# Self attention: the head products get two PSUM banks in turn, the small jobs between the tiles share one

## The edit

Bank 7 goes from the jobs to the head products. The products of even heads gather in bank 5 and those of odd heads in bank 7, so that a head's first product waits for the copy of the head before last. All jobs use bank 6: each waits until the job just before it has been read. The two semaphores `job_ps` and `job_read` of the two banks become one each, and the counts of the schedule are single numbers in place of pairs. The order of the instructions on each engine, the list of jobs and what is computed stay as they were. The core of the diff:

```diff
     def __init__(self, listed, used, keep=lambda kind, n: True):
-        self.slot, self.of, self.used = {}, {}, list(used)
-        for i, (slot, kind, n) in enumerate(listed):
+        self.slot, self.of, self.used = {}, {}, used
+        for slot, kind, n in listed:
             if keep(kind, n):
-                self.used[i % 2] = self.used[i % 2] + 1
-                self.of[kind, n] = self.slot[slot] = (kind, n, i % 2, self.used[i % 2])
+                self.used = self.used + 1
+                self.of[kind, n] = self.slot[slot] = (kind, n, self.used)
...
-        DIFF, ACC = bank[4], bank[5]
-        JOB = bank[6:8]
+        DIFF, ACC, JOB = bank[4], (bank[5], bank[7]), bank[6]
...
-        job_ps = [sem("job_ps0"), sem("job_ps1")]
-        job_read = [sem("job_read0"), sem("job_read1")]
+        job_ps, job_read = sem("job_ps"), sem("job_read")
...
             def self_job(job, jobs, n, par):
-                kind, i, k, count = job
-                o = JOB[k]
+                kind, i, count = job
+                o = JOB
...
                 elif kind == "head":
-                    pe.wait_ge(acc_ready, 1 + at(n, H, i + 1))
+                    pe.wait_ge(acc_ready, 2 + at(n, H, i + 1))
...
-                pe.wait_ge(job_read[k], count)
+                pe.wait_ge(job_read, count)
...
             def self_values(T, b, par, t):
                 h, kb = t // NB, t % NB
                 if kb == 0:
                     pe.wait_ge(acc_ready, at(b, H, h + 1))
...
-                    last = nc.tensor.matmul(ACC[64 * half:64 * half + 64], v1[:, par, kb, h],
+                    last = nc.tensor.matmul(ACC[h % 2][64 * half:64 * half + 64], v1[:, par, kb, h],
...
             def head_products(b, h):
                 act.wait_ge(pv_done, NB + at(b, TILES, (h + 1) * NB))
-                nc.scalar.activation(acc[:, h % 2], ACC[:], ACT.Copy).then_inc(acc_ready, 1)
+                nc.scalar.activation(acc[:, h % 2], ACC[h % 2], ACT.Copy).then_inc(acc_ready, 1)
...
-            nc.vector.nop().then_inc(acc_ready, 1)
+            nc.vector.nop().then_inc(acc_ready, 2)
```

More of the change, by code:

```diff
@@ L133, in schedule @@
 def schedule():
-    ahead = Jobs(SELF_AHEAD, (0, 0))
+    ahead = Jobs(SELF_AHEAD, 0)
     second = Jobs(SELF_AHEAD, ahead.used, lambda kind, n: kind in AFTER_NEXT)
     first = Jobs(SELF_JOBS, second.used, lambda kind, n: (kind, n) not in BEFORE)
-    each = len(SELF_JOBS) // 2
+    each = len(SELF_JOBS)
     def middle(b):
-        return Jobs(SELF_JOBS, [u + (b - 1) * each for u in first.used])
+        return Jobs(SELF_JOBS, first.used + (b - 1) * each)
     sixth = Jobs(SELF_JOBS, middle(B - 3).used, lambda kind, n: kind not in AFTER_NEXT)
@@ L329, in spread_norms @@
             def spread_norms(n, jobs):
-                k, count = jobs.of["ss", 1][2:]
-                sp.wait_ge(job_read[k], 1 + count)
+                sp.wait_ge(job_read, 1 + jobs.of["ss", 1][2])
                 for j in range(4):
@@ L509, in self_job @@
             def self_job(job, jobs, n, par):
-                kind, i, k, count = job
-                o = JOB[k]
+                kind, i, count = job
+                o = JOB
                 def made(what, m):
-                    pe.wait_ge(job_read[jobs.of[what, m][2]], 1 + jobs.of[what, m][3])
+                    pe.wait_ge(job_read, 1 + jobs.of[what, m][2])
                 if kind == "xT" and i == 0:
@@ L550, in self_job @@
                                                     start=(c == 0), stop=(c == KC - 1))
-                last.then_inc(job_ps[k], 1)
+                last.then_inc(job_ps, 1)
             def difference(T, par, t):
@@ L609, in _ @@
             for kind, n in (("v", 0), ("v", 1)):
-                pe.wait_ge(job_read[ahead.of[kind, n][2]], 1 + ahead.of[kind, n][3])
+                pe.wait_ge(job_read, 1 + ahead.of[kind, n][2])
             pe.wait_ge(heads_ready, 128)
@@ L852, in _ @@
         def _(act):
-            for k in range(2):
-                nc.scalar.nop().then_inc(job_read[k], 1)
+            nc.scalar.nop().then_inc(job_read, 1)
             nc.scalar.nop().then_inc(exp_done, FREE)
@@ L886, in evacuate_job @@
             def evacuate_job(job, par):
-                kind, i, k, count = job
-                act.wait_ge(job_ps[k], count)
+                kind, i, count = job
+                act.wait_ge(job_ps, count)
                 if kind == "xT":
-                    ins = nc.scalar.activation(xnT[:, i], JOB[k], ACT.Copy)
+                    ins = nc.scalar.activation(xnT[:, i], JOB, ACT.Copy)
                 elif kind == "v":
                     ins = nc.scalar.activation(v1[:, par, 2 * i:2 * i + 2, :, 0:VD],
-                                               JOB[k].rearrange("p (k h d) -> p k h d", k=2, h=H), ACT.Copy)
+                                               JOB.rearrange("p (k h d) -> p k h d", k=2, h=H), ACT.Copy)
                 else:
-                    ins = nc.scalar.activation(yT[:, i], JOB[k], ACT.Identity, scale=sub[:])
-                ins.then_inc(job_read[k], 1)
+                    ins = nc.scalar.activation(yT[:, i], JOB, ACT.Identity, scale=sub[:])
+                ins.then_inc(job_read, 1)
             def square(job):
-                kind, i, k, count = job
+                kind, i, count = job
                 j = 2 * "qk".index(kind) + i
-                act.wait_ge(job_read[k], 1 + count)
+                act.wait_ge(job_read, 1 + count)
                 nc.scalar.activation(sq[:, j], raw[:, j], ACT.Square).then_inc(sq_ready, 1)
@@ L1330, in evacuate_job @@
             def evacuate_job(job, n, par):
-                kind, i, k, count = job
-                dve.wait_ge(job_ps[k], count)
+                kind, i, count = job
+                dve.wait_ge(job_ps, count)
                 if kind in ("q", "k"):
@@ L1335, in evacuate_job @@
                     dve.wait_ge(parts_ready, 1 + at(n, 4, 0))
-                    vec.tensor_scalar(raw[:, j], JOB[k], -FLT_MAX, FLT_MAX, ALU.max, ALU.min).then_inc(job_read[k], 1)
+                    vec.tensor_scalar(raw[:, j], JOB, -FLT_MAX, FLT_MAX, ALU.max, ALU.min).then_inc(job_read, 1)
                 elif kind == "ss":
@@ L1341, in evacuate_job @@
                         dve.wait_ge(norm_written, at(n, 64, 0))
-                    vec.tensor_scalar(norm[r], JOB[k][r], COS_EPS ** 2, HAT ** -2, ALU.max, ALU.mult
-                                      ).then_inc(job_read[k], 1)
+                    vec.tensor_scalar(norm[r], JOB[r], COS_EPS ** 2, HAT ** -2, ALU.max, ALU.mult
+                                      ).then_inc(job_read, 1)
                 elif kind == "head":
-                    finish_head(i, JOB[k], job_read[k], count, par)
+                    finish_head(i, JOB, job_read, count, par)
                 else:
@@ L1348, in evacuate_job @@
                     xb = xs[:, bass.ds(n, 1), 2 * i:2 * i + 2].rearrange("p o t d -> p (o t d)")
-                    vec.tensor_tensor(xb, JOB[k], xb, ALU.add).then_inc(job_read[k], 1)
+                    vec.tensor_tensor(xb, JOB, xb, ALU.add).then_inc(job_read, 1)
             def finish_head(h, o, read, count, par):
@@ L1528, in _ @@
                 evacuate_job(job, B - 1, 1)
-            for k in range(2):
-                dve.wait_ge(job_read[k], 1 + behind.used[k])
+            dve.wait_ge(job_read, 1 + behind.used)
             new_turn()
```

## The program it belongs to

```python
# q, k, v of shape (b, H=8, n=512, ...), DH = 16; q and k in two halves
L1 = einsum('bhnd,bhmd->bhnm', l2norm(q1), l2norm(k1)) * cos_scale
L2 = einsum('bhnd,bhmd->bhnm', l2norm(q2), l2norm(k2)) * cos_scale
G  = tanh(delta_gain * (L1 - L2))
A1 = softmax(L1 + G, axis=-1)
A2 = softmax(L2 - G, axis=-1)
y  = einsum('bhnm,bhmd->bhnd', A1 - lambda_full * A2, v)
y  = y * rsqrt(mean(y * y, axis=-1) + RMS_EPS) * subln_weight * (1 - LAMBDA_INIT)
x  = x + (y.reshape(b, n, 256) @ Wo.T + bo)
```

## Where the time went without the edit

| what | value |
|---|---|
| time, median of 3 runs | 1836.08 us (1834.8 to 1837.88) |
| the profiled execution | 1840.55 us, span 1838.7 us |
| PE busy | 1558.2 us (85%) |
| DVE busy | 1069.2 us (58%) |
| ACT busy | 882.3 us (48%) |
| 200 to 780 us (580 us of the span, self attention nearly all of it): PE / DVE / ACT busy | 513.02 / 431.75 / 408.44 us |
| granted TensorE clock in that stretch | 0.96 of full speed |

### Profiler output for the unedited kernel

The page is one execution under the profiler, slowest core; times in us unless marked ns, Lnnn a source line. Parts: engine busy times, 40 slices in busy tenths (PEclk is TensorE's granted clock), DMA queues, the critical chain, the costliest instruction groups (busy, mean ns, idle before and its releaser), DMA issues.

```text
span 1838.7 us, 23434 instructions
## 1 busy us (share of the span) xinstructions
PE 1558.2 (85%) x6688; PEld 675.0 (37%) x6688; DVE 1069.2 (58%) x2107; ACT 882.3 (48%) x1157; POOL 463.4 (25%) x755
## 2 busy tenths in 40 slices
PE   3379898989999989558888988888899788899999
PEld 1122233233323223222333433333343355566766
DVE  3057777787777777437777777777778110112120
ACT  1157777677777877213545455554555300122221
POOL 2431606052341500173243342514411000000000
PEclk9689999999999999766989889999999989999999
DMA  3233122140303130033332323333231256400000
GB/s 144 63 66 75 53 52 77 29 99 25 77 28 75 37 66 1 34 108 108 102 97 79 90 75 96 94 98 97 52 96 30 59 130 155 115 12 23 17 17 23
DMA packets 99817, 127.51 MB, mean 69 GB/s; under 512 B 9328, under 2 KB 85808, under 8 KB 98448
## 3 DMA queue, kind: packets, MB, share of 16 engines
q1 hardware_dynamic: 95248, 117.26, 23.4%
q10 hardware_dynamic: 4480, 9.18, 2.0%
HBM read 91.41 MB, written 35.00 MB: 69 GB/s over the span
## 4 chain that ended last, share of the span: by engine, by line
PE 65%; DVE 12%; issue 7%; ACT 5%; DMA 4%; POOL 4%; SPq 2%; ACTq 0%; DVEq 0%; POOLq 0%
PE psum L566 10%; PE psum L670 6%; PE psum L837 6%; PE psum L828 6%; PE psum L696 6%; PE psum L682 5%; DVE SS L1326 4%; PE psum L660 3%; PE psum L537 3%; PE psum L549 3%; PE psum L647 2%; PE psum L556 2%; PE psum L579 2%; PE psum L778 2%; DVE mx L1425 2%
## 5 line engine op out<-in xcount | busy, mean ns | idle before, releaser
L1326 DVE SCALAR_TENSOR_TENSOR SS<-psum,cs,G 128x512 f32<-128x512 f32 x512 | 357.2, 744 | 160.6 <-ACT G L878 157.8
L1425 DVE TENSOR_REDUCE mx<-psum 128x1 f32<-128x512 f32 x512 | 334.7, 688 | 117.2 <-PE psum L670 113.2
L958 ACT ACTIVATE PP<-psum 128x1024 f32<-128x1024 f32 x256 | 259.7, 1021 | 218.2 <-PE psum L682 201.5
L566 PE MATMUL psum<-PP,v 128*64 128x512 f32 x1024 | 281.6, 629 | 46.1 <-ACT acc L908 42.4
L884 ACT ACTIVATE PP<-SS 128x1024 f32<-128x1024 f32 x256 | 269.2, 1051 | 34.5 <-DVE SS L1326 34.5
L878 ACT ACTIVATE G<-psum,cs 128x512 f32<-128x512 f32 x256 | 175.8, 687 | 144.9 <-PE psum L556 140.8
L670 PE MATMUL psum<-heads 96*128 96x512 bf16 x512 | 195.3, 415 | 56.7 <-DVE mx L1425 53.6
L682 PE MATMUL psum<-heads 99*128 99x512 bf16 x508 | 162.2, 404 | 13.2 <-issue 11.4
L696 PE MATMUL psum<-PP,vx 128*32 128x512 f32 x1024 | 143.0, 632 | 5.2 <-ACT PP L958 5.2
L670 PEld LDWEIGHTS psum<-heads 96*128 96x128 bf16 x512 | 51.4, 101 | 243.4 <-DVE mx L1425 194.4
L1384 DVE TENSOR_TENSOR xs<-psum,xs 128x512 f32 (+1 forms) x16 | 11.1, 692 | 181.0 <-PE psum L837 181.0
(11 more groups left out here) (187 smaller groups left out, 1941.7 us busy)
## 6 DMA issues: line engine op xcount, KB each, us to landing
scr_xk<-part SPq DMA_DIRECT2D x96, 128.0 KB
heads<-scr_xk SPq DMA_DIRECT2D x32, 384.0 KB, 4.1
sq<-scr_n SPq DMA_DIRECT2D x32, 256.0 KB
heads<-scr_q SPq DMA_DIRECT2D x32, 256.0 KB, 5.8
heads<-scr_k SPq DMA_DIRECT2D x32, 256.0 KB, 6.6
v<-in_mask SPq DMA_DIRECT2D x8, 1024.0 KB, 4.9
scr_k<-part SPq DMA_DIRECT2D x48, 128.0 KB
scr_xq<-part SPq DMA_DIRECT2D x48, 128.0 KB
```

Source lines behind the costliest of these rows:

```text
L566: last = nc.tensor.matmul(ACC[64 * half:64 * half + 64], v1[:, par, kb, h], PP[:, kb // 2, 2 * (kb % 2) + half], start=(kb == 0), stop=(kb ...
L958: nc.scalar.activation(PP[:, kb % 2, 2 * p:2 * p + 2], psum[:, 2 * p:2 * p + 2], ACT.Exp, scale=float(XD) ** -0.5).then_inc(xexp_done, 1)
L1326: vec.scalar_tensor_tensor(SS[:, kb % 2, half], PAIR[kb % 2][half][:], cs[:, half, h:h + 1], G[:, kb % 2], ALU.mult, (ALU.add, ALU.subtrac ...
L1425: vec.tensor_reduce(mx[:, i % NB, 4 * g + i // NB:4 * g + i // NB + 1], MAXB[i % 2], AX.X, ALU.max, negate=True).then_inc(m_done, 1)
```

## Forecast, written ahead of the run

The prediction took TensorE to set the pace in self attention. Stalls of 143 us less 21 us regained from the copy wait gave 122 us more, about 1957 us, range 1910 to 1995, with 0.94 for slower.

## Measured

Change in run time: +8.2%.

| | kernel before | changed kernel |
|---|---|---|
| median | 1835.44 us (1830.32 to 1837.88, 4 runs) | 1983.51 us (1980.67 to 1993.77, 4 runs) |
| ratio | | 1.0821, 95% interval 1.0776 to 1.0866: slower |
| span of the profiled execution | 1838.7 us | 1982.6 us |
| first difference to last difference (the 256 tiles) | 102.22 to 743.64: 641.4 us | 110.52 to 883.61: 773.1 us |

The span is 143.9 us longer: the first tile starts 8.3 us later, the tiles take 131.7 us more, and what follows them takes 3.9 us more.

A forecast was written before the change was run, and what follows sets the result against it.

The forecast's parts named there:

- the stalls: Between jobs in neighbouring slots: 88 waits for the previous job's read, 130 us behind VectorE and 13 behind ScalarE, 143 us more.
- the gain: TensorE's wait for the copy of a finished head, 42.4 us: half the heads avoid it, 21 us back.
- the strongest counter-case: Engines catch up in ten slots without a job, stalls vanish, all 42 us come back: 1794 us; chance of faster 0.04.
- TensorE sets the pace: In self attention TensorE is busy 513 of 580 us, in strict order, so a wait holds up everything behind it.
- The jobs before the first tile and behind the last one add a little: Jobs outside the tiles, before the first and behind the last: a little more time, given no number.

## Review

### Why the prediction was right about the stalls and wrong about the gain

The forecast was 1957 us (1910 to 1995) from 1836 us; the kernel takes 1983.5 us, 148 us more than before.

**The main cause, forecast with its size: one job bank makes neighbouring jobs wait for each other's read, and the read comes late.** A job here is a transpose, projection or sum of squares that TensorE does between two tiles. The forecast counted 88 pairs of jobs in neighbouring slots, 75 read by VectorE at 1.73 us and 13 by ScalarE at 0.98 us, 143 us. The changed kernel's trace has exactly 75 waits of TensorE for VectorE's reads, 126.9 us (1.69 us each), and 13 for ScalarE's, 11.9 us (0.92 us each): 138.8 us. The prices could be read in the trace of before, as the distance from the start of a job to the end of the read of the job before it: 1.68, 0.98 and 1.78 us there, and 1.67, 0.96 and 1.77 us of stall at the same three jobs after. They didn't overlap or vanish in slack, as the strongest counter-case had it (1794 us), since the next read waits for the logits, these for tanh, and tanh for the difference that TensorE makes behind the stalled job.

The forecast took VectorE's late read as given; the runs show that most of the loss hangs on it. With VectorE reading a job before the logits of the next tile instead of after them, the changed kernel took 1833.2 us, 150 us less, with the same banks and the same waits in the program, and TensorE's waits for VectorE's reads fell from 126.9 to 1.6 us in the tiles. With one bank for products and one for jobs, the single job bank costs 152.9 us in the old order (1990.5 against 1837.6 us) and 22.3 us in the new one (1835.0 against 1812.8 us). The Trainium skill (PSUM — Partial Sum Buffer, PSUM bank collisions raise a hardware error) makes it an error when TensorE writes a bank and quadrant while VectorE reads it, so a job can't simply start before the read. No run here shows such a collision.

**The step that failed: 21 us back from the copy wait of the finished heads.** The forecast took half of the 42.4 us for which TensorE waits on that copy as time to be won; the other half was to be swallowed by the new waits of the jobs. The copy wait did go, all of it, but little time came with it. With the second product bank taken out of the changed kernel it took 1990.5 us, 7 us more, with overlapping intervals; in the new order of VectorE the second bank gave 1.8 us by the medians and nothing by the ratios to before; with two job banks kept, and two half-sized product slots (a variant without the denominators), it gave 1.7 us. In that last pair no job waits for a read, so nothing of the kind could swallow the gain: the copy wait fell from 47.2 us to nothing, the waits for exp and for the logit sums rose by 33.6 us and TensorE's busy time by 12.4 us. In the first pair the copy wait fell by 37.7 us, those two waits rose by 22.1 us and the busy time by 6.0 us. So the larger part of the idle time in front of one instruction was a share of a wait for the ScalarE and VectorE chain, which ends a little later at the next instruction; the forecast's premise that TensorE sets the pace, from its 513 busy us in 580, did not hold there. TensorE's longer busy time went with a lower granted clock in both pairs of traces, 0.96 against 0.98 in the last pair's tiles and 0.96 against 0.97 in the first's; what brought that about stays open.

**Terms left out or too small.** "The jobs before the first tile and behind the last one add a little": the first tile starts 8.3 us later, and what follows the tiles takes 3.9 us more, 12 us together. With VectorE's new order these ends are most of what the single job bank still costs: the spans of the two profiled executions, with one job bank and with two, differ by 29.1 us, and two thirds of that lie outside the tiles. And the clock was not in the sum: the same matmuls of the tiles are 19.6 us longer in the changed kernel's trace, at a granted clock of 0.96 against 0.98. In one stretch with a granted clock of 0.80, projections behind stalls of 1.66 and 2.05 us took 3.66 and 3.59 us in place of 1.98 us. The single job bank without the second product bank shows 13.7 of the 19.6 us. The mean clock of whole executions points the same way, 0.925 to 0.933 in the four of the changed kernel and 0.933 to 0.944 in 36 of the kernel before; how much of the 19.6 us each execution has stays open.

In the trace the tiles grew by 131.7 us: 138.8 of waits for reads, 19.6 of busy time, 18.7 of new waits for exp, less 42.4 of the copy wait and 4.2 of waits for logit sums, which leaves 1.2 us. The copy, exp and logit-sum waits fell by 27.9 us together, but 12.3 us of that had gone already in the kernel with a single job bank and one product bank, so it is not all gained by the second product bank. The three misses, the gain, the ends and the clock, lay on the same side, and the time came out near the upper end of the forecast's range; it was the width of the range that took them up.

### What to carry to other kernels

The price of giving a buffer up is read in the trace of before: for each pair of uses that follow each other, take the time from the start of the second use to the end of the read of the first, and look whether what the reader does ahead of that read hangs on the waiting engine. Before a second bank is spent on it, move the read forward to where the reader waits anyway: here that was worth 150 us with one bank for the jobs. Idle time put down to one wait is time to win only if the engine finds its next inputs ready; where another chain sets the pace, the wait turns up at the next instruction.

### Not expected

- The exchange of two lines in VectorE's order made the kernel before faster as well, 1812.8 us (ratio 0.9848, 0.9809 to 0.9886). TensorE's wait for the copy of the heads fell from 42.4 to 23.7 us there. In the trace the tiles are 23.9 us shorter, 16.4 us by all of TensorE's waits together and 8.2 us by its busy time, at a granted clock of 0.99 in place of 0.98; how the order brings that about was not followed up.
- Stalls of 1.66 and 2.05 us, with work between them, went with a fall of the granted clock to its lower level: a projection behind them took 3.66 us in place of 1.98 us. Another stall, of 1.67 us, went without it: the job behind it took 1.99 us, as before. What tells the two apart is not shown.
